# Rolling the unrolled loops of a two-layer kernel back into sequencer loops on all five engines

## The chip, the cores and the metric

The kernel runs on one core of a Trainium2 chip. The metric is the device time of one execution, in microseconds (us), as the median over several runs. The core has five engines, each with an instruction stream of its own: PE (TensorE, matrix products into eight PSUM banks), DVE (VectorE), ACT (ScalarE), POOL (GpSimd) and SP (SyncE, which here only issues DMAs). They meet through semaphores: an instruction increments one when it is done, and another engine waits until it has reached a value. What reads and carries out branches, register operations and waits is called the engine's sequencer below.

## The reference

Two layers work on 1024 rows of 512 numbers. Each layer is a mixing part and a feed-forward part, and each part is followed by a normalisation and a sum with the running rows.

```python
# layer 0, mixing: linear attention, 8 heads of 128
sig_q  = elu(x @ Wq.T + bq) + 1            # every 4th of 32 heads is used
out    = repeat((sig_q @ M) / (sig_q @ z + eps), 4) @ Wo.T
# layer 0, feed-forward: ternary weights with scales, FF = 1792
hidden = silu(x @ gate_w.T) * (x @ up_w.T);  out = hidden @ down_w.T
# layer 1, mixing: attention in a window of 128, 32 query and 8 key heads,
# 4 sequences of 256 rows, rotary positions
attn   = softmax(mask(rope(q) @ rope(k).T * scale));  out = (attn @ v) @ wo
# layer 1, feed-forward: one dequantised 512x512 product with a bias
out    = x @ ((q - zp) * scale).T + bias
```

## The kernel before

**Precision.** A product of float32 matrices is made of three products of the faster 32-bit kind: each operand is split into a high part (written by ACT or POOL) and a low part (what is left, by DVE), and PE adds high times high, high times low and low times high (`product`, lines 1170 to 1174).

**Stages.** The five engine programs are written by hand, with semaphores between them, and have the same order. (1) Eight heads of linear attention (`head` on PE, ACT and DVE, `prepare_head` on POOL). (2) Seven pairs of slices of the feed-forward part (`either` and `pair` on PE, `slice_` on ACT, `pair` on DVE, `split_pair` on POOL). (3) The window attention as 34 slots (`slot` on PE, ACT, DVE and POOL): 32 steps of four sequences times eight key heads, in a pipeline of three, so that a slot projects step u, makes the scores of step u-1 and finishes step u-2. (4) The last product and the stores. SP loads weights ahead, each load behind a wait that says its buffer is free.

**Jumps that are there already.** In `either` (lines 1328 to 1335) PE loads a flag into a register and runs one of two bodies, according to whether the low parts of the ternary weights are all zero, which they are here:

```python
low = pe.value_load(inexact[0:1, odd:odd + 1].bitcast(I32))   # L1331
with pe.If(low == 0):                                         # L1332
    pair(True, p, odd, first, last)
with pe.Else():
    pair(False, p, odd, first, last)
```

So each of the seven pairs has a compare-and-branch that falls into the first body, and one behind that body which jumps over the second one.

**Loops.** All loops are Python loops: the builder runs them, and each engine's program is one long straight list with constant addresses and constant wait values. The bodies do not depend on that. Where a wait value is not a Python number, `wait_apart` (L292) puts the wait in an instruction of its own, which increments a semaphore that nobody reads (`waits_passed`); with numbers it is a plain wait, carried by the instruction behind it. Heads 0, 1, 6 and 7, the pairs 0, 5 and 6 and the slots of the first and the last two groups stand outside the loops, with their own conditions.

**Lines used below.** L1332 and L1331 are the branch and the flag load of `either`; L1277 and L1283 its first and last kinds of products. In a slot, L1172 to L1174 are projections and output products, L1384 turns the keys, L1400 turns the probabilities (`turn_p`); on DVE L1021 and L1026 are the rotary products of the queries (three instructions), L1088 and L1091 the low parts of keys and queries, L1030 the low part of the turned probabilities (`pT_lo`); on POOL L598 scales the probabilities; on ACT L743 writes the keys' high part. In a head, L655 is ACT's exponential and L887 DVE's low part of its result (`sq_lo`).

Of the kernel before, what the change touches and what calls it, by code (L numbers as in the profile page):

```python
# [20 lines left out]
KV = 8  # L21
G = 4
FF = 1792
FT = FF // P
# [14 lines left out]
def build(nc, x_in, a_w, a_wo, a_z, a_bq, f_w, f_scale, down_s, l_qkv, l_wo, d_q, d_zp, d_scale, d_bias,  # L39
          rope, rope_turned, mask, ident_in, out):  # L40
    with ExitStack() as ctx:
# [241 lines left out]
        def slots(eng, slot):  # L283
            for b in range(4):
                slot(0, 0, b, True, b >= 1, b >= 2)
            for i in range(0, (KV - 2) // 2):
                for s in range(2):
                    for b in range(4):
                        slot(2 * i + 1 + s, (1 + s) % 2, b, True, True, True)
            for b in range(4):  # L290
                slot(KV - 1, (KV - 1) % 2, b, True, True, True)
            slot(KV, KV % 2, 0, False, True, True)  # L292
            slot(KV, KV % 2, 1, False, False, True)
# [11 lines left out]
        @block.sync  # L305
        def _(sync):
            def load_x(t):
                sync.dma_start(x[:, t, :], x_in[t * P:(t + 1) * P, :]).then_inc(x_loaded[t], 16)

            def load_a(h, s):  # L310
                sync.dma_start(a_raw[:, s, :], a_w[bass.ds(h, 1), :, :].rearrange("a p n -> p (a n)"))\
                    .then_inc(a_loaded[s], 16)

            def load_wo(h, s):
                sync.dma_start(wo_raw[:, s, :, :].rearrange("p g n -> p (g n)"),
                               a_wo[bass.ds(h, 1), :, :].rearrange("a p n -> p (a n)")).then_inc(wo_loaded[s], 16)

            for t in range(4):
                load_x(t)
            sync.dma_start(ident[:], ident_in).then_inc(early_consts_in, 16)  # L320
            sync.dma_start(bq[:], a_bq).then_inc(early_consts_in, 16)
            sync.dma_start(z_col[:], a_z).then_inc(early_consts_in, 16)
            load_a(0, 0)
            for t in range(4, TILES):
                load_x(t)
            load_wo(0, 0)
            load_a(1, 1)
            load_wo(1, 1)

            def load_slice(f, s):  # L330
                sync.dma_start(f_raw[:, s, :], f_w[bass.ds(f, 1), :, :].rearrange("a p n -> p (a n)"))\
                    .then_inc(f_loaded[s], 16)

            for s in range(2):
                load_slice(s, s)
            sync.dma_start(fsc[:].rearrange("p a f -> p (a f)"), f_scale).then_inc(late_consts_in, 16)
            sync.dma_start(cos_sin[:].rearrange("p a b f -> p (a b f)"), rope).then_inc(late_consts_in, 16)
            sync.dma_start(masks[:], mask).then_inc(late_consts_in, 16)

            def load_qkv(g, s):  # L340
                sync.dma_start(qkv_raw[s][:], l_qkv[bass.ds(g, 1), :, :].rearrange("a p n -> p (a n)"))\
                    .then_inc(qkv_loaded[s], 16)

            def load_lwo(g, s):
                sync.dma_start(lwo_raw[s][:], l_wo[bass.ds(g, 1), :, :].rearrange("a p n -> p (a n)"))\
                    .then_inc(lwo_loaded[s], 16)

            load_qkv(0, 0)
            for i in range(1, KV // 2):
                for s in range(2):  # L350
                    sync.wait_ge(a_lo_set, 2 * i + s - 1)
                    load_a(2 * i + s, s)
                    sync.wait_ge(wo_pairs, 2 * i + s - 1)
                    load_wo(2 * i + s, s)
            for i in range(1, FT // 2):
                for s in range(2):
                    sync.wait_ge(f_lo_set, 6 * i + 3 * s - 3)
                    load_slice(2 * i + s, s)
            sync.wait_ge(f_acc, TILES)
            sync.dma_start(down_row[:], down_s).then_inc(down_in, 16)  # L360
            sync.wait_ge(f_acc, TILES * (FT // 2))
            sync.dma_start(cos_sin_T[:].rearrange("p a n -> p (a n)"), rope_turned).then_inc(rope_T_in, 16)
            load_lwo(0, 0)
            load_qkv(1, 1)
            load_lwo(1, 1)
            sync.wait_ge(x_added, 2 * TILES)
            sync.dma_start(bias_row[:], d_bias).then_inc(bias_in, 16)

            def load_group(g, s):
                sync.wait_ge(q_proj, 8 * (g - 1))  # L370
                load_qkv(g, s)
                sync.wait_ge(l_out, 8 * (g - 1))
                load_lwo(g, s)

            for i in range(1, (KV - 2) // 2 + 1):
                for s in range(2):
                    load_group(2 * i + s, s)
            sync.wait_ge(q_proj, 8 * (KV - 1))
            for k in range(KT):
                if k:  # L380
                    sync.wait_ge(d_step, 5 * k)
                for dst, src in ((dq_raw, d_q), (dzp_raw, d_zp), (dsc_raw, d_scale)):
                    sync.dma_start(dst[:], src[k * P:(k + 1) * P, :]).then_inc(d_loaded, 16)
            for t in range(TILES):

                sync.wait_ge(odd_added, t // 2 + 1) if t % 2 else sync.wait_ge(x_added, 3 * TILES + t // 2 + 1)
                sync.dma_start(out[t * P:(t + 1) * P, :], x[:, t, :]).then_inc(stored, 16)
            sync.wait_ge(stored, 16 * TILES)
# [3 lines left out]
        def _(pool):  # L392
# [97 lines left out]
            def split_slice(f, s, odd, loads, used):  # L490
                pool.wait_ge(f_loaded[s], 16 * loads)
                if used is not None:
                    wait_apart(pool, f_down, used)
                nc.gpsimd.tensor_scalar(f_hi[odd][:, s, :], f_raw[:, s, :], 1.0, 1.0, ALU.mult, ALU.mult)\
                    .then_inc(f_hi_set, 1)
# [2 lines left out]
                prepare_head((2 + s, 2), s, False)  # L498
            for s in range(2):
                split_slice(s, s, 0, 1, None)  # L500
            for i in range(2, KV // 2):
                for s in range(2):
                    prepare_head((2 * i + s, i + 1), s, False)

# [13 lines left out]
            def split_pair(p, odd, used):  # L518
                for s in range(2):
                    wait_apart(pool, f_loaded[s], 16 * (p + 1))  # L520
                    wait_apart(pool, f_down, used)
                    nc.gpsimd.tensor_scalar(f_hi[odd][:, s, :], f_raw[:, s, :], 1.0, 1.0, ALU.mult, ALU.mult)\
                        .then_inc(f_hi_set, 1)
# [2 lines left out]
            for k in range(KT):  # L526
                split_qkv(0, 0, k)
            split_pair(2, 0, TILES)
            for i in range(1, 3):
                for odd in (1, 0):  # L530
                    split_pair(2 * i + 2 - odd, odd, TILES * (2 * i + 1 - odd))
            norm(2)
# [77 lines left out]
        def _(act):  # L610
# [64 lines left out]
                nc.scalar.activation(not_read, f_lo[odd][:, :, :].bitcast(F32), ACT.Square,  # L675
                                     accum_out=lo_squares[:]).then_inc(squares_set, 1)

            for i in range(1, KV // 2):
                for s in range(2):
                    head(2 * i + s, s, False)  # L680
            square_lows(0, 0, True)
# [16 lines left out]
            for s in range(2):  # L698
                slice_(s, s, 0, True)
            square_lows(1, 1, False)  # L700
            for i in range(0, (FT // 2 - 3) // 2):
                for odd in (1, 0):
                    for s in range(2):
                        slice_(4 * i + 4 - 2 * odd + s, s, 2 * i + 2 - odd, False)
                    square_lows(2 * i + 3 - odd, 1 - odd, False)
# [72 lines left out]
        def _(dve):  # L778
# [159 lines left out]

            head(0, 0, True, False, ())
            head(1, 1, False, False, ())  # L940
            for i in range(1, KV // 2 - 1):
                for s in range(2):
                    head(2 * i + s, s, False, False, ())
            head(KV - 2, 0, False, False, (0, 1, 2))
# [43 lines left out]
            def qkv_low(g, parity, k):  # L988

                dve.wait_ge(qkv_hi_set, KT * g + k + 1)  # L990
                c = slice(k * QKV_W // KT, (k + 1) * QKV_W // KT)
                nc.vector.tensor_tensor(qkv_lo[parity][:, c], qkv_raw[parity][:, c],
                                        qkv_hi[parity][:, c].bitcast(F32), ALU.subtract).then_inc(qkv_lo_set, 1)

            PAIRS = FT // 2
            pair(0, 0, True, False)
            for k in range(KT):
                qkv_low(0, 0, k)
            for i in range(0, (PAIRS - 3) // 2):
                pair(2 * i + 1, 1, False, False)  # L1000
                pair(2 * i + 2, 0, False, False)
            pair(PAIRS - 2, 1, False, False)
# [166 lines left out]
        def _(pe):  # L1169
# [87 lines left out]
            head(1, 1, False, True, False)  # L1257
            pe.wait_ge(a_lo_set, 3)
            m_times_wo(2, 0, True)
            for i in range(1, KV // 2 - 1):  # L1260
                for s in range(2):
                    head(2 * i + s, s, False, False, False)
            head(KV - 2, 0, False, False, False)
# [74 lines left out]
            sum_squares(0)  # L1338
            turn(1, range(4))
            either(0, 0, True, False)  # L1340
            for i in range(0, (FT // 2 - 3) // 2):
                either(2 * i + 1, 1, False, False)
                either(2 * i + 2, 0, False, False)
            either(FT // 2 - 2, 1, False, False)
# [239 lines left out]
```

## Time and profile before

| | |
|---|---|
| median of 3 runs | 1091.69 us (1090.47 to 1092.98) |
| the profiled execution, its own time | 1091.69 us |
| its span, first to last instruction | 1089.9 us |
| instructions in the trace | 16659 |
| mean granted clock of TensorE | 0.973 |

The profiled execution is one run of the kernel; its span leaves out what lies ahead of the first and behind the last instruction, 1.8 us. In the profile an engine's busy time counts its arithmetic; branches, waits and register work of its sequencer are listed apart, with a q behind the engine's name.

### The profile page before, as it was taken

The page shows a single profiled execution, that of the slowest core. Times are in us where ns is not written, and L with a number is a line of the kernel's source. Part 1 is how long each engine was busy: PE and PEld are TensorE (multiplying, and loading weights), DVE is VectorE, ACT ScalarE, POOL GpSimd, SP SyncE. Part 2 cuts the span into 40 slices and gives each one's busy share as a digit, 9 for nine tenths or more (in the row PEclk, how much of TensorE's full clock was granted, in tenths as well). Part 3 has the DMA queues.
Part 4 walks back from the last instruction along what each step waited for, and adds up shares of the span by engine and source line. Part 5 has one row for each costly group of instructions (what it writes and reads, how often), then busy time and mean ns, then how long its engine had stood idle before and what let it go on. Part 6 is the DMA issues. An engine that isn't in the chain of part 4 may idle for free.

```text
span 1089.9 us, 16659 instructions
## 1 busy us (share of the span) xinstructions
PE 980.8 (90%) x5894; PEld 859.0 (79%) x5894; DVE 802.6 (74%) x1785; ACT 414.4 (38%) x1025; POOL 450.4 (41%) x633
## 2 busy tenths in 40 slices
PE   5899948999993889999999999999999999999876
PEld 4677736777773888888888888888888888898755
DVE  6766887766659867777776877777777777777776
ACT  5133354333334333343343333334333333433553
POOL 6965154111106643434333333433433343465552
PEclk9999969999996999999999999999999999999898
DMA  9420101111203001011011011011011010011002
GB/s 353 157 66 36 58 1 59 59 60 59 69 2 146 11 1 59 1 40 59 2 40 58 2 39 59 1 40 58 1 40 59 2 40 20 11 59 31 1 1 77
DMA packets 12043, 52.67 MB, mean 48 GB/s; under 512 B 1712, under 2 KB 2096, under 8 KB 8880
## 3 DMA queue, kind: packets, MB, share of 16 engines
q1 hardware_dynamic: 11952, 51.47, 13.4%
q8 instruction: 55, 0.90, 0.3%
q14 instruction: 36, 0.29, 0.1%
HBM read 49.37 MB, written 2.10 MB: 47 GB/s over the span
## 4 chain that ended last, share of the span: by engine, by line
PE 68%; DVE 18%; issue 7%; POOL 4%; ACT 2%; DMA 0%; DVEq 0%; ACTq 0%; POOLq 0%
PE bank L1172 16%; PE bank L1174 16%; PE bank L1173 16%; PE bank L1277 5%; PE bank L1278 5%; DVE q_by_sin L1026 4%; PE bank L1440 3%; PE bank L1400 2%; PE bank L1283 2%; PE bank L1284 2%; DVE pT_lo L1030 2%; DVE stats L796 2%; DVE stats L811 1%; DVE xn_lo L832 1%; DVE kT_lo L1088 1%
## 5 line engine op out<-in xcount | busy, mean ns | idle before, releaser
L598 POOL TENSOR_SCALAR probs<-probs,row_inv 128x128 f32<-128x128 f32 (+1 forms) x256 | 104.3, 429 | 137.1 <-DVE row_inv L1145 137.1
L557 POOL TENSOR_TENSOR qT<-q_by_cos,q_by_sin 128x512 f32<-128x512 f32 x64 | 82.4, 1287 | 187.5 <-DVE q_by_sin L1026 187.5
L736 ACT ACTIVATE probs<-probs,neg_max 128x128 f32<-128x128 f32 (+1 forms) x256 | 113.5, 444 | 97.7 <-DVE neg_max L1055 97.7
L1021 DVE TENSOR_TENSOR q_by_cos<-bank,cos_sin_T 128x512 f32<-128x512 f32 x64 | 44.2, 691 | 99.3 <-PE bank L1174 97.9
L1026 DVE TENSOR_TENSOR q_by_sin<-bank,cos_sin_T 64x512 f32<-64x512 f32 x128 | 88.1, 688 | 4.0
L1400 PE MATMUL bank<-ident,probs 128*128 128x128 f32 x384 | 61.2, 285 | 32.6 <-DVE pT_lo L1030 24.9
L722 ACT ACTIVATE pT_hi<-bank 128x512 fp32r<-128x512 f32 x96 | 57.2, 597 | 72.8 <-PE bank L1400 72.8
L728 ACT ACTIVATE oT_hi<-bank 128x512 fp32r<-128x512 f32 x64 | 37.5, 586 | 109.3 <-PE bank L1174 109.2
L1047 DVE CUSTOM_DVE_ANT_0 probs<-bank,masks 128x128 f32<-128x128 f32 (+1 forms) x256 | 78.0, 351 | 1.4 <-PE bank L1440 0.4
L1400 PEld LDWEIGHTS bank<-ident,probs 128*128 128x128 f32 x384 | 44.6, 145 | 40.8 <-DVE pT_lo L1030 32.4
L1030 DVE TENSOR_TENSOR pT_lo<-bank,pT_hi 128x512 fp32r<-128x512 f32 x96 | 65.4, 682 | 12.4 <-ACT pT_hi L722 10.5
L1172 PE MATMUL bank<-xn_hi,qkv_even_hi 128*128 128x256 f32 x256 | 74.4, 291 | 0.0
L1172 PE MATMUL bank<-xn_hi,qkv_odd_hi 128*128 128x256 f32 x256 | 73.0, 285 | 0.0
L1174 PE MATMUL bank<-xn_hi,qkv_even_lo 128*128 128x256 f32 x256 | 72.9, 285 | 0.0
L1173 PE MATMUL bank<-xn_lo,qkv_even_hi 128*128 128x256 f32 x256 | 72.9, 285 | 0.0
L1173 PE MATMUL bank<-xn_lo,qkv_odd_hi 128*128 128x256 f32 x256 | 71.6, 280 | 0.0
L1174 PE MATMUL bank<-xn_hi,qkv_odd_lo 128*128 128x256 f32 x256 | 71.6, 280 | 0.0
L1035 DVE TENSOR_TENSOR oT_lo<-bank,oT_hi 128x512 fp32r<-128x512 f32 x64 | 43.9, 685 | 30.2 <-ACT oT_hi L728 30.1
L1191 PE MATMUL bank<-ident,acc 128*128 128x128 f32 x128 | 25.0, 353 | 43.2 <-ACT acc L630 38.1
L1191 PEld LDWEIGHTS bank<-ident,acc 128*128 128x128 f32 x128 | 19.8, 182 | 48.3 <-ACT acc L630 40.1
L1277 PE MATMUL bank<-xn_hi,f_even_hi 128*128 128x512 f32 x128 | 52.1, 407 | 5.0 <-DVE xn_lo L832 3.1
L743 ACT ACTIVATE kT_hi<-bank 128x256 fp32r<-128x256 f32 x32 | 12.2, 383 | 109.8 <-PE bank L1384 109.8
(182 smaller groups left out, 3303.6 us busy)
## 6 DMA issues: line engine op xcount, KB each, us to landing
f_raw<-f_w SPq DMA_DIRECT2D x14, 768.0 KB, 4.3
wo_raw<-a_wo SPq DMA_DIRECT2D x8, 1024.0 KB, 5.0
qkv_even_raw<-l_qkv SPq DMA_DIRECT2D x4, 1536.0 KB, 6.3
qkv_odd_raw<-l_qkv SPq DMA_DIRECT2D x4, 1536.0 KB, 6.3
lwo_even_raw<-l_wo SPq DMA_DIRECT2D x4, 1024.0 KB, 4.9
lwo_odd_raw<-l_wo SPq DMA_DIRECT2D x4, 1024.0 KB, 5.0
a_raw<-a_w SPq DMA_DIRECT2D x8, 320.0 KB, 3.4
x<-x_in SPq DMA_DIRECT2D x8, 256.0 KB, 3.9
```

The source lines that it names most:

```text
L557: nc.gpsimd.tensor_tensor(qT[:, b % 2, :, 2 * j:2 * j + 2, :].rearrange("p t h c -> p h t c"), q_by_cos[:].rearrange("p (h t c) -> p h t c ...
L598: nc.gpsimd.tensor_scalar(probs[:, c], probs[:, c], row_inv[:, j:j + 1], 1.0, ALU.mult, ALU.mult).then_inc(probs_set, 1)
L722: nc.scalar.activation(pT_hi[:, j, :], bank[2 + (j + 1) % 2][:, :], ACT.Copy).then_inc(pT_hi_set, 1)
L736: nc.scalar.activation(probs[:, c], probs[:, c], ACT.Exp, bias=neg_max[:, j:j + 1], scale=SCALE, accum_out=row_sum[:, j:j + 1]).then_inc(e ...
L1026: nc.vector.tensor_tensor(by_sin[to], q[source], tab, ALU.mult).then_inc(done, 1)
L1030: nc.vector.tensor_tensor(pT_lo[:, j, :], bank[2 + (j + 1) % 2][:, :], pT_hi[:, j, :].bitcast(F32), ALU.subtract).then_inc(pT_lo_set, 1)
L1047: nc.vector.tensor_tensor_reduce(out=probs[:, c], in0=bank[sbank][:, sc], in1=m, scale=1.0, scalar=LOWEST, op0=ALU.add, op1=ALU.max, accum ...
L1172: nc.tensor.matmul(o, lhs[0], rhs[0], start=start, stop=False)
L1173: nc.tensor.matmul(o, lhs[0], rhs[1], start=False, stop=False)
L1174: return nc.tensor.matmul(o, lhs[1], rhs[0], start=False, stop=stop)
L1277: nc.tensor.matmul(o, lhs[0], rhs[0], start=start, stop=False)
L1400: last = nc.tensor.transpose(bank[2 + (j + 1) % 2][:, h * P:(h + 1) * P], probs[:, o:o + P], ident[:])
```

## The change

Twelve Python loops become loops of the engines' sequencers (`Fori`): the body stands once in the program, a register counts, and a compare-and-branch jumps back at its end. `slots` is called by four engines, so there are fifteen loops in the programs. The order of the work on each engine stays. Addresses and wait values that depend on the loop's index are now computed at run time by register instructions, and `wait_apart` inside a loop becomes an instruction of its own.

| engine | loop (line) | times round | jumps back |
|---|---|---|---|
| PE, ACT, DVE, POOL | 8 slots of two groups (L286) | 3 | 2 each |
| PE, DVE | two heads (L1260, L941) | 2 | 1 each |
| ACT | two heads (L678) | 3 | 2 |
| POOL | `prepare_head` twice (L501) | 2 | 1 |
| PE, DVE | two pairs (L1341, L999) | 2 | 1 each |
| ACT, POOL | two pairs (L701, L529) | 2 | 1 each |
| SP | loads of heads, slices, groups (L349, L355, L375) | 3, 6, 3 | 2, 5, 2 |

```diff
         def slots(eng, slot):
             for b in range(4):
                 slot(0, 0, b, True, b >= 1, b >= 2)
-            for i in range(0, (KV - 2) // 2):
+            with eng.Fori(0, (KV - 2) // 2) as i:
                 for s in range(2):
                     for b in range(4):
                         slot(2 * i + 1 + s, (1 + s) % 2, b, True, True, True)
...
-            for i in range(1, KV // 2):
+            with sync.Fori(1, KV // 2) as i:
...
-            for i in range(1, FT // 2):
+            with sync.Fori(1, FT // 2) as i:
...
-            for i in range(1, (KV - 2) // 2 + 1):
+            with sync.Fori(1, (KV - 2) // 2 + 1) as i:
...
-            for i in range(2, KV // 2):
+            with pool.Fori(2, KV // 2) as i:
...
-            for i in range(1, 3):
+            with pool.Fori(1, 3) as i:
...
-            for i in range(1, KV // 2):
+            with act.Fori(1, KV // 2) as i:
...
-            for i in range(0, (FT // 2 - 3) // 2):
+            with act.Fori(0, (FT // 2 - 3) // 2) as i:
...
-            for i in range(1, KV // 2 - 1):
+            with dve.Fori(1, KV // 2 - 1) as i:
...
-            for i in range(0, (PAIRS - 3) // 2):
+            with dve.Fori(0, (PAIRS - 3) // 2) as i:
                 pair(2 * i + 1, 1, False, False)
                 pair(2 * i + 2, 0, False, False)
...
-            for i in range(1, KV // 2 - 1):
+            with pe.Fori(1, KV // 2 - 1) as i:
...
-            for i in range(0, (FT // 2 - 3) // 2):
+            with pe.Fori(0, (FT // 2 - 3) // 2) as i:
                 either(2 * i + 1, 1, False, False)
                 either(2 * i + 2, 0, False, False)
```

## Rows read from the trace of the kernel before

**Rows 1.** The page: span, busy time and instructions of each engine.

```profile
span 1089.9 us, 16659 instructions
PE 980.8 (90%) x5894; PEld 859.0 (79%) x5894; DVE 802.6 (74%) x1785; ACT 414.4 (38%) x1025; POOL 450.4 (41%) x633
```

**Rows 2.** Busy time by stage: heads, feed-forward pairs, the 24 slots that are rolled.

```profile
core 0: us, PE busy (x) PEld busy (x) DVE busy (x) ACT busy (x) POOL busy (x), PEclk, DMA share, GB/s
20.00:142.00 122.00, 109.61 (x525) 88.96 (x524) 90.48 (x148) 39.26 (x62) 73.22 (x63) 1.00 0.28 96
...
170.00:329.00 159.00, 154.75 (x665) 122.29 (x664) 103.07 (x156) 53.01 (x68) 20.54 (x16) 1.00 0.16 53
...
412.90:919.90 507.00, 487.79 (x3336) 446.75 (x3336) 383.55 (x936) 190.83 (x600) 193.96 (x336) 1.00 0.09 32
```

**Rows 3.** Waits in the 24 slots: total us, times, longest us.

```profile
DVE q_by_cos L1021 <- PE bank L1174: 80.1, 48, 2.2
...
PE bank L1400 <- DVE pT_lo L1030: 19.3, 24, 0.8
```

**Rows 4.** Timeline of DVE over a slot's beginning: start, length, idle before.

```profile
619.46 0.69 DVE L1021 TENSOR_TENSOR q_by_cos<-bank,cos_sin_T 128x512 f32<-128x512 f32 x1 [2.11 <-PE bank L1174]
...
621.62 0.42 DVE L1088 TENSOR_TENSOR kT_lo<-bank,kT_hi 128x256 fp32r<-128x256 f32 x1
621.96 1.55 DVE L1091 TENSOR_TENSOR q1T_lo<-qT,q1T_hi 128x512 fp32r<-128x512 f32 x1
623.43 0.68 DVE L1030 TENSOR_TENSOR pT_lo<-bank,pT_hi 128x512 fp32r<-128x512 f32 x1
```

**Rows 5.** Timelines of PE, POOL and ACT around the same slot's beginning.

```profile
616.45 0.28 PE L1172 MATMUL bank<-xn_hi,qkv_odd_hi 128*128 128x256 f32 x1
...
624.16 0.33 PE L1400 MATMUL bank<-ident,probs 128*128 128x128 f32 x1 [0.81 <-DVE pT_lo L1030]
...
616.78 3.23 POOL L598 TENSOR_SCALAR probs<-probs,row_inv 128x128 f32<-128x128 f32 x8 [4.70 <-DVE row_inv L1145]
...
619.67 0.38 ACT L743 ACTIVATE kT_hi<-bank 128x256 fp32r<-128x256 f32 x1 [3.65 <-PE bank L1384]
```

**Rows 6.** Branches of line L1332, some one by one: ns min/median/max, start us.

```profile
L1332 PEldq COMPARE_BRANCH  x14: 63/189/3505, 156.4 to 328.2; - x14
...
L1332 PEldq COMPARE_BRANCH  x1: 3266/3266/3266, 185.5 to 185.5; - x1
...
L1332 PEldq COMPARE_BRANCH  x1: 63/63/63, 189.4 to 189.4; - x1
...
L1332 PEldq COMPARE_BRANCH  x1: 292/292/292, 281.0 to 281.0; - x1
```

**Rows 7.** Timeline of PE where a pair of the feed-forward part begins.

```profile
189.54 0.49 PE L1277 MATMUL bank<-xn_hi,f_odd_hi 128*128 128x512 f32 x1 [0.91 <-issue]
...
237.39 0.49 PE L1277 MATMUL bank<-xn_hi,f_odd_hi 128*128 128x512 f32 x1 [1.11 <-issue]
...
283.96 0.40 PE L1277 MATMUL bank<-xn_hi,f_odd_hi 128*128 128x512 f32 x1
```

**Rows 8.** Sequencer instructions: flag load, PE's and DVE's separate waits in slots.

```profile
L1331 PEldq TENSOR_LOAD <-inexact x6: 304/306/320, 189.0 to 306.2; - x6
...
L1455 PEldq EVENT_SEMAPHORE  x1: 51/51/51, 613.1 to 613.1; - x1
...
L298 DVEq EVENT_SEMAPHORE  x30: 21/21/21, 396.1 to 1008.8; - x30
```

**Rows 9.** Waits in the heads, 60 to 126 us: total us, times, longest us.

```profile
ACT expq L655 <- PE bank L1174: 30.4, 4, 7.6
...
PE bank L1172 <- DVE sq_lo L887: 3.9, 4, 1.0
```

**Rows 10.** DMA queues that fetch instructions: packets, MB, share of the engines.

```profile
q8 instruction: 55, 0.90, 0.3%
q14 instruction: 36, 0.29, 0.1%
```

## The prediction

> **What bounds the kernel now.** The page comes first, for the engine that sets the pace: PE is busy for 980.8 of 1089.9 us [rows 1]. Then busy time by stage, since a loop costs in the stage where it stands. In the 24 slots PE is busy for 487.8 of 507.0 us, in the feed-forward pairs for 154.8 of 159.0, in the heads for 109.6 of 122.0 [rows 2]. These three stages hold all the loops, and in all three PE is nearly the bound: whatever delays PE's sequencer for longer than PE has work queued goes into the time. Where PE is not busy, another engine holds it. The waits of the slots name one such place: PE waits for DVE's pT_lo in each of the 24 slots, 19.3 us in all, 0.8 at a time [rows 3]. The timelines show why. DVE starts its rotary products when PE's first projection is done and then runs six instructions back to back, from 619.46 to the end of pT_lo at 624.11 (the first and three later ones are shown) [rows 4]; PE starts its next transposes at 624.16 after 0.81 us of idling [rows 5]. So in a slot the second place where a delay counts in full is this chain on DVE. The others have room: POOL's scaling of the probabilities ends at 620.01 and PE does not wait for it, ACT had been idle for 3.65 us before its first work, DVE for 2.11 us [rows 4, 5].
>
> The last view is that of sequencer instructions, which no busy share counts. The trace of before has jumps already. Line L1332 has 14 branches: seven that fall through, 63 to 97 ns, and seven that jump over a body. Of these, three took 0.28 to 0.32 us (one with 292 ns is shown) and four 3.25 to 3.5 us (one with 3.266 is shown; the longest is the 3505 ns of the whole line) [rows 6]. The reader is to see that a jump has two prices, ten times apart. The second goes with a fetch of instructions, which the queues q8 and q14 bring in pieces of 16 and some 8 KB (0.90 MB over 55, 0.29 over 36) [rows 10].
>
> **What the change removes.** No arithmetic and no transfer of data. The programs get shorter, but the fetch takes 0.3% and 0.1% of the DMA engines [rows 10], and in straight code nothing waits for it: nothing is gained there.
>
> **What it adds: jumps back.** A jump back over a body longer than what the sequencer holds has the high price, and I take 3.3 us for each of PE's four: a body of eight slots has 1112 matrix products, each with a weight load (the 3336 of 24 slots by three [rows 2]), 2224 instructions in all. If q8 is PE's, its 55 pieces carry the 11788 products and loads of the page, some 214 to a piece [rows 1, 10], so this body is ten pieces long. The two others, two heads (236 products and loads) and two pairs of two bodies each (over 900), are longer than a piece too. What each costs is 3.3 us less what PE still has queued.
> - *Slots (2 jumps).* The separate wait ahead of the next slot's projection is carried out on PE's sequencer at 613.1 and its product starts at 616.45 [rows 5, 8]: PE's sequencer is at least 3.3 us ahead at the end of a slot. So a jump is just covered, between 0 and, if the lead were gone, 3.3 us. I take 0.4 each for the count, the compare and the first wait values behind it: 0.8.
> - *Pairs (1 jump).* The loop's jump stands right behind the jump over the second body, and behind the queue that has to cover both. After a dear jump over the body PE idles 0.91 to 1.11 us (the least and the most of four are shown) [rows 7], part of it for the flag load of 0.306 us and the branch behind it [rows 6, 8]. A second 3.3 us follows uncovered: +3.3. If the jump over the body is a cheap one, the sequence is 281.0 + 0.29 + 0.06 + 3.3 us, and 0.75 more until a product (from 188.8, where the branch of 185.5 ends, to 189.54): 285.4, against 283.96 now [rows 6, 7], +1.4. I take the middle, 2.4.
> - *Heads (1 jump).* PE waits for DVE's sq_lo in each head, about 1.0 us [rows 9], with 24 output products queued behind, at the stage's mean of 109.61 / 525 = 0.21 us: 5.0 us of cover [rows 2]. 0, at most 1.
> - *The other engines.* DVE's jumps fall into the 2.11 us before its rotary products, plus the 2 us of work queued before them; ACT's into 3.65, POOL's behind its eight queued scalings, 3.23 us, and the rest before the 4.70 us that it idles ahead of the next [rows 4, 5]. In the heads ACT waits 7 us for a projection before each exponential [rows 9]. 0; without this cover DVE's two would cost 3.3 - 2.11 = 1.2 each. SP jumps nine times, but the complete list of waits of the slots has no wait for a transfer; its loads start a group of four slots ahead. 0.
>
> **What it adds: wait values at run time.** Every wait in a body needs its value computed: some 24 a slot on PE, 36 on DVE, 15 on ACT, 10 on POOL. The trace of before has no register instruction. The nearest rows are the sequencer's own: a branch that falls through, 63 ns, a separate wait, 51 ns on PE and 21 on DVE, and as the upper end a flag load, 306 ns [rows 6, 8]. PE: 24 x 0.063 = 1.5 us a slot, hidden as long as its sequencer is 3 us ahead. DVE: the values for the chain can be computed in the 2.11 us before it; each instruction on the chain runs 0.34 us or longer, so later ones hide too. Lower end 0. Upper end: the chain's five waits with two register instructions of 63 ns each, none hidden, 0.63 a slot or 15 us in 24. I take two that show, 0.126 x 24 = 3.0 us, near the lower end since idle time stands ahead of the chain. The eight separate waits for scores (DVE, 8 x 21 ns) and POOL's one lie in the idle time of rows 5 that PE does not wait for [rows 5, 8]. In the heads two values ahead of each ACT exponential are on the chain to sq_lo: 0.13 x 6 rolled heads = 0.8 at most; I take 0.4. Addresses of loads, biases and scales by register: 0, for the same cover.
>
> **Sum.** 0.8 (slots) + 2.4 (pairs) + 0 (heads) + 3.0 and 0.4 (wait values) = 6.6 us, and nothing is gained. The profiled execution took 1091.69 us (span 1089.9 and 1.8 around it), which is also the median. 1091.7 + 6.6 = 1098.3; I say **1098 us**, 0.6% slower.
>
> **The Trainium skill on jumps.** "Advanced Engine Details and Errata", section "Control Flow Timing", gives about 108 ns for a compare-and-branch. By it PE's four jumps would cost 0.4 us together and never outrun the queue, and the sum would be 3.8 us instead of 6.6. The trace speaks against it as the whole price: the cheapest jump that is taken took 0.28 us and four took 3.25 to 3.5. "Runtime: NRT & Kernel Launch", section "Instruction fetch mechanics", says that a taken branch to a target outside the two fetched pages stalls until a DMA has brought the page; this agrees with the two prices, and it speaks against the change, since a loop over a long body is such a branch every time.
>
> **Rivals.**
> - *Nothing to measure.* All run-time values hide and so do the jumps but the one of the pairs: 0 to 2 us, 1091 to 1093.8. For it: the idle time ahead of each chain and PE's lead of 3.3 us. Against it: the pairs' jump has no cover.
> - *Each wait holds its sequencer.* If an instruction whose wait value comes from a register can't be queued ahead, each engine loses its lead. Then the chain on DVE costs its upper end, 15 us, PE's two slot jumps lose their cover (2 x 3.3), the pairs' 3.3: 25 us, 1117; with only half of DVE's chain exposed (7.5) and the 6.6 of jumps kept at their forecast 3.2, 1102.4. For it: nothing in straight code can show it. Against it: waits are carried in instructions now and would be with registers.
> - *Faster.* The code ahead of the pairs becomes shorter by two heads and more, so all bodies lie elsewhere in the fetched pieces. Four of the six jumps over a body that PE has to wait for are dear now; 0.91 to 1.11 us of idle PE each, 3.9 in all, against 0 to 0.3 after a cheap one [rows 7]. If all become cheap, 3.9 is gained and the pairs' jump costs 1.4; with the run-time values hidden, that is -2.5, 1089.2. It decides for faster only if all four become cheap. For it: three of seven are cheap now. Against it: the body that is jumped over grows by the register instructions, which makes far targets likelier.
>
> **How the numbers follow.** About 0.2%, 2.2 us, is what a measurement of this kernel can tell from no change. The forecast (1094 to 1103, its own range: slot values of 0.3 a slot give 7 us, none gives 0, and the jumps 1 to 4): 0.5. Nothing to measure: 0.24. Each wait holds: 0.17. Faster: 0.09. So slower 0.67, same 0.24, faster 0.09. The range goes from 1090, which leaves out most of the faster case, to 1110, halfway into the case of held waits: about 0.15 is left out.
>
> **What would show it.** Branches at L286, L1260 and L1341 on PE with 3.2 to 3.5 us each; PE idle 1.4 to 4.3 us once at the end of the second rolled pair; a slot that stays at 21.1 to 21.4 us, with the wait for pT_lo grown from 0.8 to about 0.9; no new wait of PE at the slot's begin over 0.5 us; POOL and ACT with the same idle times, and SP with no wait behind a transfer. The prediction is wrong if the wait for pT_lo reaches 1.1 us or more (held waits), if PE idles in the middle of a run of products (its sequencer has become the bound), or if a jump back is as cheap as 0.3 us.

## The result and the profile after

| | before | after |
|---|---|---|
| median | 1092.34 us (4 runs, 1090.47 to 1093.03) | 1107.33 us (4 runs, 1103.83 to 1113.73) |
| ratio | | 1.0154, 95% interval 1.0119 to 1.0191 |
| span of the profiled execution | 1089.9 us | 1107.1 us |

The change made the kernel slower by 1.5%. The forecast was 1098 us, slower, with a range of 1090 to 1110: sign and range held, but the change cost about 15 us, not the 6.6 of the sum. Ten more runs of the changed kernel are on record; over all fourteen the median is 1109.8 us, 17.4 above the kernel before. They spread with the granted clock of the run: 0.973 in that of 1103.83 us, 0.963 in that of 1113.73.

The page and the windows by stage of the changed kernel, which answer to [rows 1, 2]. The windows begin and end at the same work as those of before, so their lengths can be compared (columns as in [rows 2]).

```profile
span 1107.1 us, 18196 instructions
...
PE 986.6 (89%) x5894; PEld 861.1 (78%) x5894; DVE 805.6 (73%) x1785; ACT 414.1 (37%) x1025; POOL 451.7 (41%) x633
```

```profile
20.00:143.30 123.30, 111.40 (x531) 89.58 (x529) 90.41 (x148) 38.96 (x62) 73.91 (x63) 1.00 0.26 95
...
171.30:334.10 162.80, 156.35 (x665) 123.09 (x664) 103.21 (x156) 53.50 (x68) 20.59 (x16) 0.99 0.15 51
...
417.50:936.60 519.10, 491.75 (x3337) 449.41 (x3337) 386.06 (x937) 190.91 (x600) 194.68 (x336) 0.99 0.09 32
```

The arithmetic is the same (5894 products), with 1537 more instructions of the sequencers. The span grew by 17.2 us: 12.1 in the 24 slots (507.0 to 519.1), 3.8 in the pairs (159.0 to 162.8), 1.3 in the heads (122.0 to 123.3), and nothing else over 0.5.

**The slots: a jump back with two stalls.** The first lines are the sequencer rows of L286 at the first of the two jumps back (ns, start us); the next are PE's timeline there.

```profile
L286 PEldq COMPARE_BRANCH  x1: 3379/3379/3379, 597.4 to 597.4; - x1
...
L286 DVEq COMPARE_BRANCH  x1: 67/67/67, 600.9 to 600.9; - x1
...
L286 DVEq FUSED_REGOPS  x1: 108/108/108, 603.9 to 603.9; - x1
```

```profile
600.42 0.40 PE L1174 MATMUL bank<-lwo_even_hi,oT_lo 128*128 128x512 f32 x1
601.23 0.36 PE L1172 MATMUL bank<-xn_hi,qkv_odd_hi 128*128 128x256 f32 x1 [0.41 <-issue]
...
601.54 0.28 PE L1174 MATMUL bank<-xn_hi,qkv_odd_lo 128*128 128x256 f32 x1
604.02 0.39 PE L1172 MATMUL bank<-xn_hi,qkv_odd_hi 128*128 128x256 f32 x1 [2.20 <-issue]
...
604.60 0.30 PE L1173 MATMUL bank<-xn_lo,qkv_odd_hi 128*128 128x256 f32 x1
...
605.55 0.41 PE L1172 MATMUL bank<-xn_hi,qkv_odd_hi 128*128 128x256 f32 x1
```

The branch takes 3.38 us, near the 3.3 that the prediction assumed, and the queue nearly covers it: PE idles 0.41. Then three products run and PE idles 2.20 more. At the second jump the branch takes 3.89 us and the two stalls are 0.88 and 2.39. The instruction queue brings two pieces from 597.5 to 605 us, one that starts during the branch (598.4) and one at 601.7, behind it:

```profile
q8 instruction: 2, 0.03, 1.5%
```

The same stretch in the windows shows what follows (the column behind POOL is the granted clock):

```profile
600.00:605.00 5.00, 2.39 (x14) 1.73 (x13) 0.90 (x2) 0.22 (x2) 3.24 (x8) 0.97 0.02 7
605.00:610.00 5.00, 5.00 (x33) 5.00 (x33) 1.61 (x3) 1.07 (x3) 0.00 (x0) 0.69 0.01 3
...
775.00:780.00 5.00, 1.73 (x9) 1.30 (x8) 0.69 (x1) 0.00 (x0) 3.24 (x8) 0.88 0.02 7
780.00:785.00 5.00, 5.00 (x36) 5.00 (x36) 1.67 (x3) 1.07 (x3) 0.00 (x0) 0.78 0.01 3
```

Around and after the second stall PE's clock falls from 2.4 to 1.2 GHz for a while; the products then follow each other every 0.21 us instead of 0.12. From the windows (0.03 + 0.31) x 5 = 1.7 us are lost at the first jump, (0.12 + 0.22) x 5 = 1.7 at the second, an estimate that counts some idle time with it. Measured from one turning of the keys to the next, the two slots with a jump last 25.84 and 26.37 us instead of 21.2: 4.6 and 5.2 us more, of which the idle times and the clock are 4.3 and 5.0.

**The slots: 0.09 us in each.** The waits for pT_lo, which answer to [rows 3], and the groups of DVE in the 24 slots (busy us, mean ns of one behind the bar):

```profile
PE bank L1400 <- DVE pT_lo L1030: 22.2, 25, 0.9
```

```profile
L1091 DVE TENSOR_TENSOR q1T_lo<-qT,q1T_hi 128x512 fp32r<-128x512 f32 x24 | 39.2, 1632 | 0.0
```

In one slot POOL's sum, which answers to the instructions behind [rows 4], and the register instructions of L555 that stand ahead of it:

```profile
631.81 1.29 POOL L557 TENSOR_TENSOR qT<-q_by_cos,q_by_sin 128x512 f32<-128x512 f32 x1 [1.56 <-DVE q_by_sin L1026]
```

```profile
L555 POOLq ALU_OP  x18: 35/35/35, 457.3 to 934.0; - x18
```

DVE's q1T_lo takes 1.63 us instead of the 1.55 of before [rows 4], and pT_lo behind it is 0.09 us later: 24 x 0.088 = 2.1 us. DVE's own instructions follow each other without gaps as before. What moved is POOL's: its sum starts 1.58 us behind the start of q_by_sin (630.23 to 631.81) where it was 1.49 (620.18 to 621.67), and q1T_lo, which runs beside it, gets longer. In each of the 24 slots of both kernels q1T_lo ends 0.55 us behind the end of POOL's sum, so what POOL starts later DVE ends later. In the list of single instructions POOL's wait for q_by_sin is carried by the sum itself before; in the loop it is carried by a register instruction ahead of the sum.

**The pairs: joins, not the jump back.** PE's timeline and the branches at the joins, which answer to [rows 6, 7]:

```profile
193.24 0.49 PE L1277 MATMUL bank<-xn_hi,f_odd_hi 128*128 128x512 f32 x1 [1.68 <-issue]
...
312.06 0.49 PE L1277 MATMUL bank<-xn_hi,f_even_hi 128*128 128x512 f32 x1 [1.54 <-issue]
```

```profile
L1332 PEldq COMPARE_BRANCH  x1: 3597/3597/3597, 188.4 to 188.4; - x1
...
L1341 PEldq COMPARE_BRANCH  x1: 237/237/237, 241.0 to 241.0; - x1
...
L1332 PEldq COMPARE_BRANCH  x1: 174/174/174, 262.3 to 262.3; - x1
```

The jump back takes 0.24 us. The two joins of the second round take 0.17 us each. The four dear joins now leave 1.68, 1.64, 1.59 and 1.54 us of idle time, 6.45 in all, where they left 0.91, 0.95, 1.11 and 0.96, 3.93 in all [rows 7]: +2.5 us. In the first, from the branch's end to the next weight load, there were a wait, the flag load and a branch, 0.73 us; now there are two register instructions, two separate waits, the flag load, the branch and one more register instruction, 1.19 us. That is 0.46 of the 0.77; the rest is the branch itself, 3.60 for 3.27 us. Over all four, 1.7 of the 2.5 us are such instructions behind the branch (in the third the jump back is among them, so its 0.24 us do count there); the rest is branches of another length, from 0.57 us shorter to 0.59 longer, and less work queued at two of them. The rest of the 3.8 us lies at the stage's beginning, where the granted clock was 0.91 from 171 to 191 us in this execution.

### The profile page after: what moved, and what is told of

Its sections match the earlier page's. It is cut to its first block, busy times and chain, and to the rows that moved or that the text cites. A ratio compares the mean times of both kernels' runs of the same rounds, so it can differ in the third digit from the quotient of the medians.

```text
span 1107.1 us, 18196 instructions
## 1 busy us (share of the span) xinstructions
PE 986.6 (89%) x5894; PEld 861.1 (78%) x5894; DVE 805.6 (73%) x1785; ACT 414.1 (37%) x1025; POOL 451.7 (41%) x633
## 4 chain that ended last, share of the span: by engine, by line
PE 67%; DVE 18%; issue 8%; POOL 4%; ACT 2%; DMA 0%; DVEq 0%; ACTq 0%; SPq 0%; POOLq 0%
PE bank L1172 16%; PE bank L1174 16%; PE bank L1173 15%; PE bank L1277 5%; PE bank L1278 5%; DVE q_by_sin L1026 3%; PE bank L1440 2%; PE bank L1400 2%; PE bank L1283 2%; PE bank L1284 2%; DVE pT_lo L1030 2%; DVE q_by_cos L1021 2%; DVE stats L796 2%; DVE stats L811 1%; DVE xn_lo L832 1%
```

## The experiments

The theory after the result: PE's jump back over the slots costs some 10 us through two fetches and the clock; POOL's wait costs 2; the joins and heads the rest; jumps back over a short way cost nothing. The rivals are that register instructions in all engines cause the loss, and that a jump back has one price whatever its body. Each ratio is against runs of the kernel before on the same chip, whose medians were 1092.3 to 1092.9 us.

**PE's loop of slots written out.** The other fourteen loops stay.

```diff
-            with eng.Fori(0, (KV - 2) // 2) as i:
...
+            with ExitStack() as loop:
+                rounds = range(0, (KV - 2) // 2) if eng is nc.tensor else [loop.enter_context(eng.Fori(0, (KV - 2) // 2))]
+                for i in rounds:
...
```

> The changed kernel, with the loop over the 24 slots written out on PE alone; it stays a loop on DVE, ACT and POOL, and all other loops stay. Theory: PE's two jumps back in the slots (3.4 and 3.9 us, then idle again after three products) cost 4.7 and 5.2 us of the 16.5. Then 1107 - 9.9 = about 1097, every slot 21.2 us, and no slot of 25 us. Rival 1, values computed at run time are the cost on every engine: 1104 or more, since DVE, ACT and POOL keep theirs. Rival 2, the jumps of DVE, ACT or POOL hold the slot: the two slots of 25.8 and 26.4 us stay, 1106.

Measured: 1101.65 us, ratio 1.0061 (1.0040 to 1.0082). That is between the theory's 1097 and the 1104 of the first rival. The slots decide between them: from one turning of the keys to that 24 slots later they take 509.8 us here, 519.0 in the changed kernel and 507.1 in the kernel before, so PE's two jumps, of all fifteen loops, are worth 9.1 us there. The whole time fell by 5.7 us against the table's four runs of the changed kernel, by 8.1 against all fourteen; in this execution the clock fell after two of the joins (0.69 from 215 to 220 us, 0.74 from 245 to 250), which it had not in that of the changed kernel. The two slots in which DVE, ACT and POOL still jump last 21.49 and 21.44 us, 0.3 more than their neighbours, and their wait for pT_lo is the longest of the stage:

```profile
PE bank L1402 <- DVE pT_lo L1032: 22.8, 25, 1.2
```

DVE's branch itself takes 67 ns, but in the changed kernel's rows above its next instruction stands 2.9 us behind it: DVE's fetch does not show inside the branch. It comes out of the idle time ahead of the rotary products but for 0.3 us.

**The head of PE's loop at the beginning of a fetched piece.**

```diff
-            with eng.Fori(0, (KV - 2) // 2) as i:
+            at = mybir.EngineType.PE
+            how = dict(head_slot={at: 0}) if eng is nc.tensor else {}
+            with nc.Fori(0, (KV - 2) // 2, engines=OrderedEngineSet([eng.engine]), **how) as i:
```

> The changed kernel, with the first instruction of PE's loop over the slots placed at the start of a fetched piece of 256 instructions. Theory: the loop's head lies a few instructions ahead of the end of a piece, so a jump back waits for two fetches, one for the head and one for what follows it. Then the second idle time of each jump (2.20 and 2.39 us) goes, the first (0.4 to 0.9) stays, and TensorE's clock need not fall behind it: 4.0 to 8 us less, 1099 to 1103, with slots of about 22 instead of 25.8 and 26.4 us. Rival, the second idle time comes from run-time values or from DVE: nothing changes, 1107.

Measured: 1100.87 us, ratio 1.0068 (1.0045 to 1.0091). The branch is as dear as before, but there is one stall instead of two, and the granted clock stays at 1.00 in windows around both jumps:

```profile
L289 PEldq COMPARE_BRANCH  x1: 3825/3825/3825, 596.3 to 596.3; - x1
```

```profile
600.49 0.36 PE L1175 MATMUL bank<-xn_hi,qkv_odd_hi 128*128 128x256 f32 x1 [0.80 <-issue]
```

The two slots last 22.27 and 22.11 us, 1.0 more than their neighbours instead of 4.6 and 5.2. So the second stall is a second fetch: by this the loop's head lay some three products ahead of the end of a piece. The run below with two skips in the pairs, in which this code merely lies elsewhere, agrees: one stall at each jump, 0.60 and 0.52 us, and slots of 22.1 and 22.0 us.

**A branch hint on PE's loop.**

```diff
...
+            how = dict(hint_back_edge=True) if eng is nc.tensor else {}
...
```

```profile
L289 PEldq BRANCH_PREFETCH_HINT  x3: 36/40/50, 430.0 to 770.0; - x3
...
L289 PEldq COMPARE_BRANCH  x3: 88/563/875, 599.0 to 939.1; - x3
```

The jump stays and its cost is gone, which shows that the fetch was the cost and not the loop. The 24 slots fall by 9.2 us, to 509.7. The whole time is 3.5 us over the expected 1097; in this execution the heads took 2.2 us more than in that of the changed kernel, with a granted clock of 0.80 from 31 to 46 us where it was 1.00.

**POOL's two waits in the other order.**

```diff
                     def rotate_q(j):
-                        pool.wait_ge(q_sin, 2 * u + j + 1)
                         if not (isinstance(u, int) and u < 2):
                             pool.wait_ge(score_done, 3 * (u - 1))
+                        pool.wait_ge(q_sin, 2 * u + j + 1)
```

> The changed kernel, with two waits of POOL's rotate_q in the other order: first the one whose value comes from a register instruction, then the one that arrives late (q_sin). Theory: the steady slot grew from 21.14 to 21.23 us because POOL's register instruction runs only after q_sin has arrived, so POOL's sum starts 0.085 us later and holds DVE's q1T_lo, which runs beside it, as much longer: here 21.14 again, 24 x 0.085 = 2 us less, 1105. Rival, the 0.09 us are DVE's own register instructions: 21.23 stays, 1107.

Measured: 1108.22 us, ratio 1.0131 (1.0097 to 1.0165). The time alone says nothing, since the changed kernel's own runs lie up to 10 us apart; the slots say it: 21.14 us again, and

```profile
L1091 DVE TENSOR_TENSOR q1T_lo<-qT,q1T_hi 128x512 fp32r<-128x512 f32 x24 | 37.1, 1547 | 0.0
```

```profile
PE bank L1400 <- DVE pT_lo L1030: 20.2, 25, 0.9
```

```profile
PE bank L1400 <- DVE pT_lo L1030: 3.5, 4, 0.9
```

The second waits are those of the last slots, from 937 us, which are written out with constants: there the new order makes it 0.9 us, where it was 0.8. In them the wait for q_sin became a separate wait of 17 ns. So it isn't the register alone that costs: in either kind an instruction stands between the wait that ends last and the work, and POOL's sum starts later, by 0.09 us behind the register instruction and by 0.07 behind the separate wait.

**The joins of the kernel before, moved by padding.** No loop at all.

```diff
             pe.wait_ge(den_read, 2 * KV)
+            pe.addr_align(256, offset=50, max_nops=0)
             sum_squares(0)
```

> The kernel before, straight-line, with one thing added: padding ahead of the pairs' program on PE, so that the jumps at the end of L1332's first body land in a piece of instructions that has already been brought. Theory (a far jump is dear by where its target lies against the fetched pieces, not by what it does): the four joins that take 3.25 to 3.5 us now take about 0.3 us, their idle times of 0.91 to 1.11 us on PE go to 0.3 or less, and the time falls by 2.5 to 3.9 us, to 1088.5 to 1089.5 us. Rival (the price lies with the jump whatever its target): the joins keep 3.3 us and the time stays at 1092 within 0.5.

Measured: 1091.51 us, ratio 0.9983 (0.9967 to 0.9998). Half a hit: the first four joins take 0.28 to 0.39 us instead of 3.25 to 3.5, but the next two, at 279 and 304 us, take 3.76 and 3.84. In straight code each body lies elsewhere in its piece, and this one padding didn't place them all. The price goes with the target, as the theory says; the gain was 1.2 us, not 2.5 to 3.9.

**All slots written out, the rest rolled.**

```diff
-            with eng.Fori(0, (KV - 2) // 2) as i:
+            for i in range(0, (KV - 2) // 2):
```

> The changed kernel with the loops of the slots written out on all engines, those of the heads, the pairs and SP kept. It measures what these cost alone. Theory (the joins inside the pairs became dearer, 1.54 to 1.68 us of idle PE for 0.91 to 1.11, since register instructions stand behind them; the jumps back of heads and pairs take 0.24 us and cost nothing): slots of 21.14 us with a wait for pT_lo of 0.80, pairs 2.5 to 4 us longer, heads under 1.5 longer: 1095 to 1097.5 us, 3 to 5 us above the kernel before. Rival (the heads and pairs cost nothing, all that is left over is in the slots): within 1.5 us of the kernel before.

Measured: 1097.71 us, ratio 1.0041 (1.0025 to 1.0058). So the loops that are left, of heads, pairs and SP, cost 4.5 to 5 us. The slots are at 21.14 us with a wait for pT_lo of 0.8 again. The joins are dear four times:

```profile
PE bank L1277 <- issue: 6.4, 4, 1.9
```

**The pairs' second body four times as long.** It is jumped over with these data, so nothing more is executed.

```diff
-                    pair(False, p, odd, first, last)
+                    for _ in range(1 if isinstance(p, int) else 4):
+                        pair(False, p, odd, first, last)
```

> The changed kernel with the second body of each rolled pair, which is jumped over with these data, written four times over. Nothing more is executed; the body of the loop is only longer. Theory (a jump back is cheap when its target is still held by the sequencer, 0.24 us in the pairs now, and dear when the body is longer than that): the jump back at L1341 takes 3.3 to 3.9 us and so do the joins of the second round, which take 0.17 us now; the pairs get 4 to 7 us longer and the time is 1111 to 1115 us. Rival (the jump back in the pairs is cheap by its kind, as it goes with few products queued): the jump back and the second round's joins keep 0.17 to 0.25 us and the time stays at 1107 within 2.

Measured: 1104.83 us, ratio 1.0106 (1.0077 to 1.0134). The theory missed; on the jumps the rival had it (the time is below that of the changed kernel since the slots' code lies elsewhere in its pieces, and the two slots with a jump last 23.6 and 23.1 us). The jump back and the second round's joins:

```profile
L1342 PEldq COMPARE_BRANCH  x1: 237/237/237, 242.5 to 242.5; - x1
```

```profile
L1332 PEldq COMPARE_BRANCH  x3: 66/174/180, 265.5 to 288.1; - x3
```

The distance doesn't count, then. That left two readings: a jump back at the end of a pair is cheap by its kind, or what counts is the code that was passed through, since most of what is jumped over isn't fetched: from 170 us to the jump back q8 brings seven pieces here and six in the changed kernel.

**Nine skips, and two, at the end of a round of pairs.** Each skip goes to the next piece of 16 KB, so a round passes through nine (two) pieces more without computing anything.

```diff
                 either(2 * i + 2, 0, False, False)
+                for n in range(9):     # 2 in the second kernel
+                    pe.addr_align(256, offset=200 - 20 * n, max_nops=0)
```

> The changed kernel; at the end of the body of PE's loop of pairs stand nine skips over padding, each into the next piece of 16 KB, so that a round passes through nine pieces more. Nothing is computed there. Theory (the sequencer keeps the pieces that it passed through last, a few of them; a jump back into one that is kept is cheap, whatever distance lies between): the jump back at L1341 takes 3.3 to 3.9 us instead of 0.24, and the joins of the second round 3.3 us instead of 0.17. Rival (a jump back at the end of a pair is cheap by its place, as it was with the body four times as long): 0.24 and 0.17 us. The skips themselves cost time, some 0.3 us each where the next piece is there already and up to 3.3 where it isn't: 1112 to 1165 us.

> The same with two skips, two pieces more for a round. Theory (a few pieces are kept, more than the four or so of a round of pairs and fewer than the ten of a round of slots): with six the jump back still takes 0.24 us and the second round's joins 0.17. Rival (no more is kept than a round of pairs needs): 3.3 us each. 1108 to 1115 us.

Measured: 1169.9 us with nine (over the 1165 expected, as eight of the nine skips took 3 us in each round) and 1105.65 with two (one run each). With nine skips, the jump back, and the joins of the second round one by one:

```profile
L1341 PEldq COMPARE_BRANCH  x1: 5004/5004/5004, 268.1 to 268.1; - x1
```

```profile
L1332 PEldq COMPARE_BRANCH  x1: 3187/3187/3187, 296.4 to 296.4; - x1
...
L1332 PEldq COMPARE_BRANCH  x1: 3599/3599/3599, 320.6 to 320.6; - x1
```

With two:

```profile
L1341 PEldq COMPARE_BRANCH  x1: 252/252/252, 244.6 to 244.6; - x1
```

```profile
L1332 PEldq COMPARE_BRANCH  x4: 66/123/179, 267.9 to 292.9; - x4
```

The number of pieces that a round passes through decides; a number of jumps would not do, since the dear round of slots has none inside. The instruction queue's packets in such rounds (packets, MB): two skips, from 170 us to the jump back, with the pair ahead of the loop; nine skips, the second round; a round of eight slots of the changed kernel.

```profile
q8 instruction: 7, 0.11, 0.6%
```

```profile
q8 instruction: 13, 0.21, 1.1%
```

```profile
q8 instruction: 10, 0.16, 0.4%
```

A round of at most seven pieces was kept (in the second round with two skips, and in that of the changed kernel from 242.5 to 308 us, q8 brought nothing), rounds of ten and thirteen were not. The Trainium skill, "Runtime: NRT & Kernel Launch", section "Instruction fetch mechanics", gives TensorE 128 KiB for instructions, filled in blocks of 16 KiB, which is eight; these rows agree. The same section's rule of a window of two pages, beyond which a taken branch stalls, does not hold for PE here: the pairs' jump back crosses more than two and takes 0.24 us. The measurement decides.

**PE's loop of pairs alone, without and with the padding.** The kernel before with one of the fifteen loops.

```diff
+            pe.addr_align(256, offset=50, max_nops=0)      # second kernel only
             sum_squares(0)
...
-            for i in range(0, (FT // 2 - 3) // 2):
+            with pe.Fori(0, (FT // 2 - 3) // 2) as i:
```

> The kernel before with one of the fifteen loops: PE's pairs. Theory (the jump back costs 0.24 us and hides nothing; the joins of the first round and of the last two pairs stay dear, with 1.6 us of idle PE instead of 0.95 since register instructions stand behind them; the second round's joins become cheap): between 1091 and 1095 us. The forecast on record for this loop (a jump of 3.3 us without cover, 2.4 us): 1094.5 to 1096 us.

> The kernel before with PE's loop of pairs and the padding ahead of them, all else written out. Theory (with the padding all seven joins cost 0.3 us or less, as in the run with the three repairs, and nothing else changes): the four idle times of 0.91 to 1.11 us go, 3 to 4 us are gained: 1088.5 to 1089.5 us, below both kernels. Rival (PE's gain there is given back by a later wait, since the pairs' tail waits for a transfer or for DVE): 1091 to 1092.5 us.

Measured: 1095.94 us without, ratio 1.0038 (1.0022 to 1.0055), 1 us over what the theory expected and within what the forecast on record gave for this loop, but not for its reason: the four dear joins leave 6.2 us of idle PE, and the jump back takes 0.24. With the padding 1088.69 us, ratio 0.9966 (0.9944 to 0.9988). All branches of L1332 of this kernel, and the stage:

```profile
L1332 PEldq COMPARE_BRANCH  x14: 63/131/298, 156.6 to 323.8; - x14
```

```profile
170.20:324.60 154.40, 154.07 (x665) 122.04 (x664) 102.95 (x156) 52.92 (x68) 20.59 (x16) 1.00 0.16 54
```

No join takes over 0.3 us, and PE is idle for 0.33 us in 154.4, where it was 4.25 in 159.0 [rows 2]. This version is faster than both kernels. Here the loop helps: its two rounds have the same places in the fetched pieces, so one padding could set them all.

**All loops, with three repairs.** The changed kernel with the hint, POOL's order and the padding.

> The changed kernel with three repairs together: the branch hint on PE's loop of slots, POOL's wait for the scores ahead of its wait for the sine product, and the padding ahead of PE's pairs. Theory (each of the three removes its own cost): 1100.5 with the hint alone, less 2.0 for 24 slots of 0.088, less 1.5 to 4 for the joins: 1094 to 1097 us. Rival (the costs overlap, so that repairing one uncovers another): 1099 or more.

Measured: 1091.65 us, ratio 0.9993 (0.9980 to 1.0006), no difference from the kernel before and better than the expected 1094 to 1097. All joins take 0.3 us or less, the jumps back over the slots 0.35 and 0.36, and the slots are at 21.1 us but for the two in which DVE jumps (0.3 more). The expectation had counted 1.5 to 4 us for the joins, but the padding takes all 6.45 us of their idle time, also the 3.93 that the kernel before has. So the three repairs take away as much as the change cost, but not only what it cost: against PE's loop of pairs alone with the same padding, 1088.69 us, 3 us remain. In the profiled executions 2.8 us of difference lie in the heads, where the granted clock was 0.81 from 31 to 46 us here and 1.00 there, and 0.8 in the 24 slots.

## Why the prediction was right in sign and too small

The forecast's own mechanism was given 1094 to 1103 us. The measured 1107 lies above it, in the stretch that was left open for held waits, which did not happen; that the range held was luck. Of the three signs by which the prediction said it would be wrong, two appeared: PE idles in the middle of a run of products (2.20 and 2.39 us), and two jumps back take less than 0.3 us.

- *The price of a far jump.* Right for PE's two in the slots, 3.4 and 3.9 us; the two others, 0.24 and 0.25, were not far in that sense.
- *Cover of the slots' jumps, 0.8 us for both.* This is the step that failed. The cover was judged well, "a jump is just covered": 0.41 and 0.88 us of idle time come directly behind the branches, 1.3 in all. What the step left out is that the fetched piece can end right behind the loop's head, so that a second fetch follows with three products as cover and leaves 2.2 to 2.4 us of idle time, and that PE ran at 1.2 GHz behind it, which cost some 1.7 us per jump. The term measured 9.8 us (4.6 and 5.2), where its upper bound was 3.3 for a jump.
- *The pairs' jump, 2.4 us.* The stage grew by 3.8, but the reason given was wrong. The body was longer than a piece, and I took that as "longer than what the sequencer holds": it held the six or seven of the run with two skips. The jump back took 0.24 us. What grew was the idle time at the four dear joins, by 2.5 us, of which 1.7 are register instructions, waits and the jump back behind their branches.
- *The heads' jump, 0.* Right in size; it took 0.25 us, so the cover of 5.0 us wasn't needed. (Two heads are 268 products and loads in the trace, not 236; that changes nothing.)
- *Other engines' jumps, 0.* Nearly: 0.3 us for each of the two in the slots, behind DVE.
- *Wait values in the slots, 3.0 us.* Near in size, 2.1, and within 21.1 to 21.4 us a slot, with a wait for pT_lo of 0.9 as forecast. But not by two register instructions on DVE's chain: those were hidden. The place was POOL's sum; the prediction had put POOL down as having room.
- *Heads' wait values, 0.4.* Near: from a head's first product to the next one's the four rolled heads of PE take 15.00, 15.16, 15.00 and 15.02 us, where each took 14.9, 0.6 us together; the longest is the one with the jump back. The rest of the heads' 1.3 us in this execution stays open.
- *The rival of held waits* is refuted: PE still had 3.4 us queued at the first jump, and DVE's chain grew by 0.09 us a slot, not 0.6. *The rival of a gain* by cheap joins was the right mechanism in the wrong kernel: the second round's joins did become cheap, others became dearer, and placing them gave 3.6 us.
- The Trainium skill's 108 ns for a compare-and-branch ("Advanced Engine Details and Errata", "Control Flow Timing") met none of PE's taken jumps without a hint: 0.16 to 0.40 us to code that had been brought, 2.9 us and more elsewhere.

## What to carry to other kernels

Before rolling a loop, count the 16 KB pieces that one round passes through, from the instruction queue's packets: on PE the jump back over a round of some six or seven took 0.24 us, and one over a round of ten cost 4.6 to 5.2 us (1.0 with the loop's head at the beginning of a piece). Put the head of a long loop at the beginning of a piece, or give the jump a hint, and look in the timeline for the second stall behind the first. When a wait turns from a constant into a register's value, check which instruction carries it: the wait that ends last belongs in the instruction that uses its result.

## What the runs showed of the hardware

- A skip to the neighbouring piece takes 0.19 us once, and then 2.9 to 3.5 us each time when skips follow each other: what is fetched ahead reaches no further than about one piece.
- The branch of PE shows its fetch in its own length (3.4 us); that of DVE shows 67 ns and the fetch appears as a gap of 2.9 us behind it.
- DVE's q1T_lo took 1.55 or 1.63 us, depending on whether POOL's sum beside it began 0.09 us earlier or later against it; POOL's sum took 1.29 both times, and q1T_lo ended 0.55 us behind it each time. Beside POOL's scaling of the probabilities instead of the sum, at 391 and 1037 us, it took 0.68 and 1.02.
